# A second pair of scores moved to the head of TensorE's step

**Trace summary.** How to read it: one execution, slowest core, us unless ns; L and a number is a source line. 1 busy time by engine, 2 the same in 40 slices (tenths; PEclk the granted TensorE clock), 3 DMA queues, 4 the chain that set the end, 5 groups by cost and what they waited for, 6 DMA issues and landing times. The chain is left out here.

```text
span 5935.1 us, 82745 instructions
## 1 busy us (share of the span) xinstructions
PE 3886.6 (65%) x20996; PEld 1969.6 (33%) x20996; DVE 3859.2 (65%) x16073; ACT 3127.5 (53%) x5068; POOL 1684.5 (28%) x1119
## 2 busy tenths in 40 slices
PE   6498885765276537655366676566526656666999
PEld 5344442333133313332133233233313332332444
DVE  2233225887788768877788788688868886884000
ACT  1011113785378537856386688578627866882000
POOL 0000002442145224423243344244314433441000
PEclk8799886565556556655565566556555665666999
DMA  2301010000000000000000000000000000002111
GB/s 91 135 29 43 36 43 23 5 4 17 2 5 4 17 2 5 4 17 4 2 4 14 8 4 4 17 5 4 13 6 5 4 14 8 4 4 97 69 67 56
DMA packets 84896, 133.14 MB, mean 22 GB/s; under 512 B 24748, under 2 KB 63296, under 8 KB 79713
## 3 DMA queue, kind: packets, MB, share of 16 engines
q1 hardware_dynamic: 53478, 80.75, 3.9%
q10 hardware_dynamic: 30876, 46.65, 2.1%
HBM read 82.53 MB, written 44.83 MB: 21 GB/s over the span
## 5 line engine op out<-in xcount | busy, mean ns | idle before, releaser
L860 POOL TENSOR_TENSOR near<-side,gap 128x512 f32<-128x512 fp8e4 (+14 forms) x480 | 1070.4, 2247 | 2115.0 <-DVE prob L1205 1785.2
L1005 ACT ACTIVATE junk<-gap,thr 128x512 fp8e4<-128x512 f32 (+14 forms) x960 | 1202.5, 1253 | 270.6 <-DVE thr L1104 228.2
L890 PE MATMUL at_ps_s<-at_kt,at_qt 32*128 32x512 f32 (+3 forms) x2560 | 1000.0, 916 | 435.8 <-DVE gap L1072 395.0
L922 PE MATMUL at_ps_o<-pt,v_sb 128*32 128x128 f32 x8704 | 603.2, 361 | 701.6 <-ACT pt L989 693.2
L1119 DVE MAX8 cand<-near 128x8 f32<-128x128 f32 (+20 forms) x5280 | 931.9, 252 | 81.6 <-POOL near L860 74.0
L910 PE MATMUL at_ps_t<-at_id_sb,prob 128*128 128x128 f32 x4352 | 958.2, 372 | 0.0
L1072 DVE TENSOR_SCALAR_CACHE_REDUCE gap<-at_ps_s 128x1024 f32<-128x1024 f32 (+7 forms) x768 | 670.4, 910 | 314.4 <-PE at_ps_s L897 208.7
L1005 ACT ACTIVATE side<-gap,thr 128x512 fp8e4<-128x512 f32 (+14 forms) x480 | 600.4, 1251 | 433.3 <-DVE thr L1109 421.0
L910 PEld LDWEIGHTS at_ps_t<-at_id_sb,prob 128*128 128x128 f32 x4352 | 680.2, 190 | 258.9 <-issue 227.6
L989 ACT ACTIVATE pt<-at_ps_t 128x512 f32<-128x512 f32 x1088 | 624.7, 589 | 247.6 <-PE at_ps_t L910 246.3
L1205 DVE SCALAR_TENSOR_TENSOR prob<-gap,cut,prob 128x512 f32<-128x512 f32 (+14 forms) x480 | 652.6, 1416 | 108.9 <-DVE flag L1168 88.3
(11 more groups left out here) (164 smaller groups left out, 3708.7 us busy)
## 6 DMA issues: line engine op xcount, KB each, us to landing
qk_d<-qk SPq DMA_DIRECT2D x16, 1024.0 KB, 3.9
xin<-x SPq DMA_DIRECT2D x16, 512.0 KB, 3.9
xt_d<-xt ACTq DMA_DIRECT2D x16, 512.0 KB, 2.6
h_xt<-xt_d ACTq DMA_DIRECT2D x4, 2048.0 KB, 14.1
w_sb<-wqk SPq DMA_DIRECT2D x8, 1024.0 KB, 6.7
at_kt<-qk_d SPq DMA_DIRECT2D x8, 1024.0 KB, 5.2
at_qt<-qk_d SPq DMA_DIRECT2D x128, 64.0 KB, 1.9
at_d<-ot ACTq DMA_DIRECT2D x128, 64.0 KB, 1.6
```

The source lines that it names most:

```text
L860: nc.gpsimd.tensor_tensor(near[:, r % 2, 0:n], side[:, r, 0:n], gap_of(s, r, n), ALU.mult).then_inc(near_ready, 1)
L890: mm = pe.matmul(ps_s[:, ch % 2, k:k + w], qt[rows, s % 4], kt[rows, k0 + k:k0 + k + w], start=True, stop=not diagonal, skip_group_check=True)
L922: mm = pe.matmul(ps_o[HD * r:HD * (r + 1), 0:P], v_sb[:, j], pt[:, b % 2, bass.ts(r, P)], start=(j == 0), stop=(j == plan.tile[s]), skip_g ...
L1005: nc.scalar.activation(signs, gap_of(s, r, N), ACT.Sign, bias=thr[:, s % 3, r:r + 1], scale=-ODD, accum_out=sums[:, s % 2, n, r:r + 1], sa ...
```

**Starting point.**

| what | value |
|---|---|
| median of 3 runs | 5943.2 us (5930.32 to 5945.99) |
| the profiled execution | 5937.12 us, its span 5935.1 us |
| busy: TensorE / VectorE | 3886.6 us (65%) / 3859.2 us (65%) |
| busy: ScalarE / GpSimd | 3127.5 us (53%) / 1684.5 us (28%) |
| mean granted clock of TensorE | 0.664 |
| copies of turned inverses, L1017 | 128, idle before them 385.6 us |
| waits of VectorE's L1072 | 314.4 us, of it 208.7 for scores by L897 |

**Task.**

```python
qr, kr = apply_rope(q, cos, sin), apply_rope(k, cos, sin)
draft = einsum('bhqd,bhkd->bhqk', qr, kr) + causal
_, draft_indices = top_k(draft, num_remain)          # num_remain = 205
mask = where(causal_future, neg, zeros_at(draft_indices))
attn = softmax(qr @ kr / sqrt(32) + mask)
out = (attn @ v) @ Wo.T
return x + out + ffn(xn)                             # ffn: x@W + b + low-rank term by soft top 2 of 8
```

**Modification.** Three lines are put into TensorE's program at the head of each step. The first piece of `ahead` (from the step k = 1 on this is the second pair of scores of tile k+1, since the first was made in the step before) is issued ahead of `turn_inverse(k - 2)` and of the first run of blocks. What is then left of `ahead` goes on as before: its first piece goes with the first run of blocks, the rest behind `spread_inverse`. The programs of the other engines, the buffers and the semaphores are the same. The diff is whole:

```diff
                 for k in range(NB + 3):
 
                     ahead = [(k + 1, p) for p in pairs(k + 1)[1 if k else 0:]] if k + 1 < NB else []
+                    for piece in ahead[:1]:
+                        scores(*piece)
+                    ahead = ahead[1:]
                     if 0 <= k - 2 < NB:
                         turn_inverse(k - 2)
                         blocks(k - 2, block_runs(k - 2)[0], ahead[:1])
```

**Outcome.** New time over old: 1.0283, so slower.

| | before | after |
|---|---|---|
| median | 5937.0 us (5930.3 to 5946.0, 4 runs) | 6104.7 us (6102.3 to 6110.2, 4 runs) |
| span of the profiled execution | 5935.1 us | 6100.3 us |
| mean granted clock of TensorE | 0.664 | 0.661 |
| busy: TensorE / VectorE / ScalarE | 3886.6 / 3859.2 / 3127.5 us | 3855.7 / 3859.8 / 3121.3 us |

The ratio is 1.0283 (95% interval 1.0264 to 1.0302). No engine is busy for longer in any amount that counts (VectorE 0.6 us more, TensorE 30.9 us less); the 165.2 us that the span grew by are idle time. The changed file is three lines longer, so it has L1008 for L1005, L992 for L989, L1020 for L1017, L1075 for L1072, L1092 for L1089 and L1112 for L1109.

What follows compares the result with a forecast made beforehand. A loop between VectorE and ScalarE sets the pace, fed by TensorE. Late inverses cost 7 x 2.1 = 15 us a group, 120 us over 8 groups, less some 5 us for earlier scores: 6058 us, range 5975 to 6130 us.

Steps and rivals of the forecast that it cites:

- the second pair would hardly come earlier: Second pair of scores, put first in TensorE's step: at most half a microsecond earlier, in steps with narrow tiles.
- The 5 us that the forecast credited for earlier scores in narrow steps: Whole kernel: some 5 us taken off the 120 us loss for earlier scores in narrow steps.
- the inverses would be turned about 5.8 us later: TensorE's turn of the inverses moves from 2499.22 to about 2505.0, 5.8 us later; ScalarE's probes and exponentials start later too.
- ScalarE's 2.69 us of idle time: ScalarE's wait for the better guess ahead of the second probes, 2.69 us, absorbs that much of the delay.
- about 3.1 us fall on the loop: VectorE already waited 1.44 us for the second probes, so the remaining 3.1 us of delay lengthen the VectorE-ScalarE loop.
- The steps up to the sixth, in which the tiles grow: First steps of each group of heads, while tiles grow: ScalarE has room, waiting 4.87 us for the last guess; nothing counted.
- some 2.5 us of it: Growing tiles: of ScalarE's 4.87 us wait for the last guess, about 2.5 us taken as the guess's own arithmetic.
- 7 steps of 2.1 us: Later steps of each group of heads: 7 x 2.1 = 15 us lost, over 8 groups 120 us.
- about a microsecond less in each because ScalarE's copies of blocks: Later steps: about a microsecond less loss in each, as ScalarE's copies of blocks, which now wait for TensorE, come later anyway.
- the 1 to 4 forecast: Loss per step of 1 to 4 us in about seven later steps of a group, less where the second pair is narrow.
- the inverse would be the one thing in the way: Head of ScalarE's program: it begins with the copy of the inverses, turned 5.8 us later, so its probes start late.
- The way to a faster kernel that the forecast named: ScalarE's idle times swallow its late start; VectorE's score waits shorten half a microsecond in 104 steps: about 5900 us; faster 0.07.

**Why the prediction was right on the main mechanism and too low by 47 us.**

The main cause of the longer time: the change puts the turn of the inverses and of the first blocks behind scores that can't start before VectorE has read the pair before them. ScalarE's program asks for the inverses first and for the first block right behind its first probe, so its probes start up to 5.7 us late, and where ScalarE has no idle time left VectorE waits for the probes (114.9 us before, 276.6 after). With the change kept and ScalarE alone reordered, four probes ahead of those copies, the kernel took 5940.4 us against 5940.1 before: the late turns cost nothing once ScalarE doesn't ask for them first. With the change the loss is 167.7 us (5937.0 to 6104.7), where the forecast of 6058 us counted 115 on top of 5943.

- **That the second pair would hardly come earlier: right.** In 12 of the 13 steps of a group it started at the same offset, 2.64 us into the wide steps before and after. The 5 us that the forecast credited for earlier scores in narrow steps didn't come: VectorE's waits for scores are 314.4 us before and 314.7 after.
- **That the inverses would be turned about 5.8 us later and ScalarE's probes with them: right.** In step 11 of a group (a group of four heads has one step for each tile of 128 queries, and some to fill and drain the pipeline), read in both timelines, the copy moved by 5.67 us (from 0.64 to 6.31 us into the step). With only the inverse moved and the first block left early the kernel took 6098.5 us; of that loss 92.5 us are VectorE's longer waits for probes, as in the change, and 63.3 us are longer waits for scores, which the change doesn't have.
- **That ScalarE's 2.69 us of idle time would absorb part and about 3.1 us fall on the loop: right** for that step, which grew by 3.08 us. The steps up to the sixth, in which the tiles grow, cost nothing, as forecast; in the sixth ScalarE's idle time ahead of its third probes shrank from 4.87 to 2.57 us. The forecast kept back some 2.5 us of it as the time that VectorE's arithmetic for the guess takes; in the steps 7 to 11 of the changed kernel the wait is down to 1.64 us, so the room was, by estimate, 0.9 us larger.
- **The term that was mis-sized: 7 steps of 2.1 us,** which made 6058 us of what was measured as 6104.7. It was six steps with 3.4 us on average (1.4 to 5.6). The forecast took off "about a microsecond less in each because ScalarE's copies of blocks" would come later anyway. No such relief showed: idle time ahead of those copies rose from 247.6 to 274.5 us. Without the deduction the same sum, 7 x 3.1 = 22 us a group, would have given some 174 us, near the 168 measured, but partly by luck: it has one step too many, and the longest step, 5.6 us against the 1 to 4 forecast, has another cause as well, the next point.
- **What the forecast didn't see: the third pair.** The change also moves it ahead of the second block where the first run has two, which is one step per group. With this alone the kernel took 5987.5 us, that one step, the ninth, being 5.8 us longer on average; inside the whole change, where the inverse and the first block are late too, the step is no longer than that (43.1 us before; 48.7 to 49.6 with the change, 48.7 to 49.7 with the third pair alone). The costs of the gates don't add up: the last one that ScalarE meets sets the step.
- **That the inverse would be the one thing in the way: too simple.** With the inverse put back to the head and the first block left behind the scores the kernel still took 6051.7 us, a third of the loss back: ScalarE passed the inverse and stood 4.64 us at the first block.
- **The way to a faster kernel that the forecast named**, ScalarE's idle times swallowing the whole delay, happened in the steps 2 to 6 and 13 and 14 of a group; in the steps between only a part was swallowed.

The Trainium skill says, on the page "PSUM — Partial Sum Buffer", section "Engine vs sequencer instructions", that the queues of ScalarE and VectorE are strictly first in, first out and that matmuls start and complete in program order. The traces agree: TensorE idled 2.10 us ahead of the moved scores with the inverse ready behind them, and ScalarE idled 6.74 us ahead of the inverse's copy, while its probes, which with the other order run in that time, stood behind it.

**What to carry to other kernels.**

Before work is moved ahead on an in-order engine, look at what it will wait for there: a piece that waits for a buffer gives its wait to all that it overtakes. Then follow what was overtaken into the first instruction of its consumer, and on to the next ones, as several gates in a row each hide the next; the cost per step is the delay less the consumer's idle time up to the hand-over, and that has to be read in wide, narrow, growing and shrinking steps separately. A consumer that does its independent work first makes such an order harmless, as here, where it gave back the whole 2.8%.

**What the runs showed of the hardware.**

Nothing of the hardware was unexpected. TensorE's mean granted clock was 0.664 before and 0.661 after, in spite of 165 us more of idle time, and the instructions took about as long (910 ns for VectorE's mean read of scores in both, 372 and 374 ns for TensorE's mean turn of a block), so the loss is waiting alone.
